# Exponentials and roundings of 1536 columns in the second pass of a self attention, in two PSUM buffers of three banks

### What is the reference?

```python
def fq_zero(x, bits=W_BITS):
    levels = 2.0 ** bits - 1.0
    delta = jnp.maximum(jnp.max(x), 1e-08) / levels
    q = jnp.clip(jnp.round(x / delta), 0.0, levels) * delta
    return x + jax.lax.stop_gradient(q - x)

def attention(x, ctx, Wq, Wk, Wv, Wo, bo, heads):      # heads = 20, dh = 16
    ...
    scores = jnp.einsum('bhnd,bhmd->bhnm', q, k) * dh ** (-0.5)
    w = jax.nn.softmax(scores, axis=-1)
    w = fq_zero(w)
    out = jnp.einsum('bhnm,bhmd->bhnd', w, v)
    out = out.transpose(0, 2, 1, 3).reshape(b, n, c)
    return out @ Wo + bo
```

### Which lines change?

The 1280 blocks of 512 score columns (four heads a step, 320 steps) are counted through as units. Three units make a run of 1536 columns that may span two steps; the 427th run has two. The same six PSUM banks are seen as two buffers of three banks; the exponential's output has 3 buffers of 1536 columns (4 of 1024 before), the rounded weights have 4 of 1536 (6 of 1024 before). A step ends one run or two, and VectorE rounds the first of them ahead of the step's other work and the second behind it.

```diff
--- before.py
+++ after.py
@@ -1192,8 +1192,10 @@
     arena = Arena(nc.arena, QKC * B * S + B * S // P * D // 2)
     zT, xn, xT = arena.sb([P, 3, S]), arena.sb([P, 2, D]), arena.sb([P, 2, 3, P])
     vs = st.sb("vs", [P, 2, GH, TB, 32], BF16)
-    w = st.sb("w", [P, 4, 1024])
-    wq = st.sb("wq", [P, 6, 1024], BF16)
+    UNITS, RUN, WRING, QRING = STEPS * B * GH, 3, 3, 4
+    RUNS = -(-UNITS // RUN)
+    w = st.sb("w", [P, WRING, RUN * 512])
+    wq = st.sb("wq", [P, QRING, RUN * 512], BF16)
     zs = st.sb("zs", [P, 2, S])
     later_x = st.sb("later_x", [P, TB, D])
     wo, bo = st.sb("wo", [P, 3, D]), st.sb("bo", [P, D])
@@ -1202,6 +1204,15 @@
     var, rstd, root = st.sb("var", [P, TB]), st.sb("rstd", [P, TB]), st.sb("root", [P, TB])
     SB = 3
     ps_s, ps_z, ps_o = st.ps("ps_keys", [P, SB, 1024]), st.ps("ps_z", [P, 512]), st.ps("ps_o", [P, 512])
+
+    ps_runs = ps_s.rearrange("p a n -> p (a n)").rearrange("p (r n) -> p r n", r=2)
+
+    def columns(run):
+        return 512 * min(RUN, UNITS - RUN * run)
+
+    def runs_of(step):
+
+        return [m for m in range(RUNS) if (min(RUN * m + RUN, UNITS) - 1) // GH == step]
 
     def ps_q(b, t):
 
@@ -1325,15 +1336,16 @@
                 qh, kt = divmod(u, TB)
                 if u == 0 and p == 0:
                     pe.wait_ge(loaded[n % 2], 16 + per_load * (n // 2))
-                m = 2 * step + p
-                if m >= SB:
-
-                    pe.wait_ge(exped, m - SB + 1)
                 for a in range(2):
                     h = 2 * p + a
-                    last = nc.tensor.matmul(ps_s[:, m % SB, a * 512:(a + 1) * 512], ks[n % 2][:, h, kt * P:(kt + 1) * P],
+                    m, place = divmod(GH * step + h, RUN)
+                    if place == 0 and m >= 2:
+
+                        pe.wait_ge(exped, m - 1)
+                    last = nc.tensor.matmul(ps_runs[:, m % 2, place * 512:(place + 1) * 512], ks[n % 2][:, h, kt * P:(kt + 1) * P],
                                             qs[n % 2][:, h, qh * 512:(qh + 1) * 512], start=True, stop=True)
-                last.then_inc(scored, 1)
+                    if 512 * (place + 1) == columns(m):
+                        last.then_inc(scored, 1)
 
             def product(step):
                 n, u = divmod(step, U)
@@ -1343,11 +1355,11 @@
                 if kt == 0 and step:
 
                     pe.wait_ge(copied, 2 * n + qh)
-                pe.wait_ge(rounded, 2 * step + 2)
+                pe.wait_ge(rounded, (GH * step + GH - 1) // RUN + 1)
                 for h in range(GH):
+                    m, place = divmod(GH * step + h, RUN)
                     last = nc.tensor.matmul(ps_z[32 * h:32 * h + 32, :], vs[:, n % 2, h, kt, :],
-                                            wq[:, (2 * step + h // 2) % 6, (h % 2) * 512:(h % 2 + 1) * 512],
-                                            start=kt == 0, stop=kt == TB - 1)
+                                            wq[:, m % QRING, place * 512:(place + 1) * 512], start=kt == 0, stop=kt == TB - 1)
                 last.then_inc(used, 1)
 
             def out(b, t, m):
@@ -1415,12 +1427,12 @@
 
         @block.scalar
         def _(act):
-            for n in range(2 * STEPS * B):
-                act.wait_ge(scored, n + 1)
-                if n >= 4:
-
-                    act.wait_ge(rounded, n - 3)
-                act.activation(w[:, n % 4, :], ps_s[:, n % SB, :], ACT.Exp).then_inc(exped, 1)
+            for m in range(RUNS):
+                act.wait_ge(scored, m + 1)
+                if m >= WRING:
+
+                    act.wait_ge(rounded, m - WRING + 1)
+                act.activation(w[:, m % WRING, 0:columns(m)], ps_runs[:, m % 2, 0:columns(m)], ACT.Exp).then_inc(exped, 1)
 
             for c, (_, size) in enumerate(CHUNKS):
                 keys = nc.context.kT[0][0:size, c, :].rearrange("p (b k) -> p b k", b=B)
@@ -1429,13 +1441,13 @@
 
         @block.vector
         def _(dve):
-            def round_weights(step, p):
-                n = 2 * step + p
-                dve.wait_ge(exped, n + 1)
-                if step >= 3:
-
-                    dve.wait_ge(used, step - 2)
-                dve.tensor_scalar(wq[:, n % 6, :], w[:, n % 4, :], MAGIC, MAGIC, ALU.add, ALU.subtract).then_inc(rounded, 1)
+            def round_weights(m):
+                dve.wait_ge(exped, m + 1)
+                if m >= QRING:
+
+                    dve.wait_ge(used, (RUN * (m - QRING) + RUN - 1) // GH + 1)
+                dve.tensor_scalar(wq[:, m % QRING, 0:columns(m)], w[:, m % WRING, 0:columns(m)], MAGIC, MAGIC, ALU.add,
+                                  ALU.subtract).then_inc(rounded, 1)
 
             def copy(n, qh):
                 dve.wait_ge(used, U * n + (qh + 1) * TB)
@@ -1515,8 +1527,8 @@
 
             for step in range(STEPS * B + END):
                 n, u = divmod(step, U)
-                if step < STEPS * B:
-                    round_weights(step, 0)
+                for m in runs_of(step)[0:1]:
+                    round_weights(m)
                 if u == 1 and 1 <= n <= NG:
                     copy(n - 1, 1)
                 if u == TB + 1 and n < NG:
@@ -1537,8 +1549,8 @@
                     q_largest(*tile)
                 if tile := due(step, queried_at, TURN_GAP):
                     q_copy(*tile)
-                if step < STEPS * B:
-                    round_weights(step, 1)
+                for m in runs_of(step)[1:]:
+                    round_weights(m)
 
 
 class OutWeights:
```

### Where does the old version spend its time?

How to read it: one execution, slowest core, us unless ns; L and a number is a source line. 1 busy time by engine, 2 the same in 40 slices (tenths; PEclk the granted TensorE clock), 3 DMA queues, 4 the chain that set the end, 5 groups by cost and what they waited for, 6 DMA issues and landing times. The chain is left out here.

```text
span 2529.4 us, 26196 instructions; the slowest of 8 cores (2517.0 to 2529.4 us)
## 1 busy us (share of the span) xinstructions
PE 1867.7 (74%) x8460; PEld 760.9 (30%) x8460; DVE 1861.5 (74%) x2632; ACT 1738.5 (69%) x2635; POOL 439.5 (17%) x490
## 2 busy tenths in 40 slices
PE   7989766566655555558889999996336996996686
PEld 5644311111110011011234343345004355323344
DVE  3963489999999999957799998996685112873415
ACT  3235289999999899979999999991773203464202
POOL 1221240220220223010010100101772003221001
PEclk9989899998999999979999999998558998998898
DMA  6130031111122122012222222210216002313000
GB/s 169 46 108 9 26 66 25 42 42 21 47 42 45 23 42 36 15 38 38 35 35 35 52 39 56 35 22 26 83 43 166 1 0 67 68 30 105 16 0 11
DMA packets 58670, 113.96 MB, mean 45 GB/s; under 512 B 11371, under 2 KB 43179, under 8 KB 53515
## 3 DMA queue, kind: packets, MB, share of 16 engines
q1 hardware_dynamic: 57735, 111.47, 19.3%
q10 hardware_dynamic: 800, 0.82, 0.1%
HBM read 78.22 MB, written 26.12 MB: 41 GB/s over the span
## 5 line engine op out<-in xcount | busy, mean ns | idle before, releaser
L1055 DVE TENSOR_REDUCE s1r_ntops<-s1m_ps_rows 128x1 f32<-128x1024 f32 x640 | 726.0, 1209 | 16.0 <-PE s1m_ps_rows L1023 16.0
L1076 ACT ACTIVATE s1m_ps_rows<-s1m_ps_rows,s1r_ntops 128x1024 f32<-128x1024 f32 x640 | 696.4, 1088 | 17.7 <-DVE s1r_ntops L1055 17.7
L1023 PE MATMUL s1m_ps_rows<-s1m_mks,s1m_mqs 128*128 128x512 bf16 x1280 | 390.6, 394 | 303.9 <-ACT s1m_ps_rows L1076 299.5
L1423 ACT ACTIVATE s1a_w<-s1a_ps_keys 128x1024 f32<-128x1024 f32 x640 | 593.5, 1124 | 20.0 <-PE s1a_ps_keys L1334 15.3
L1438 DVE TENSOR_SCALAR s1a_wq<-s1a_w 128x1024 bf16<-128x1024 f32 x640 | 436.3, 706 | 72.5 <-ACT s1a_w L1423 70.2
L1334 PE MATMUL s1a_ps_keys<-s_arena 128*128 128x512 bf16 x1280 | 375.0, 385 | 32.5 <-ACT s1a_w L1423 23.0
L1023 PEld LDWEIGHTS s1m_ps_rows<-s1m_mks,s1m_mqs 128*128 128x128 bf16 x1280 | 77.0, 98 | 619.0 <-ACT s1m_ps_rows L1076 599.4
L1348 PE MATMUL s1a_ps_z<-s1a_wq,s1a_vs 128*32 128x512 bf16 x1280 | 128.1, 391 | 33.7 <-DVE s1a_zs L1444 19.5
L1334 PEld LDWEIGHTS s1a_ps_keys<-s_arena 128*128 128x128 bf16 x1280 | 91.0, 98 | 192.6 <-ACT s1a_w L1423 117.5
L1076 ACT ACTIVATION_READ_ACCUMULATOR s1m_ps_rows<-s1m_ps_rows,s1r_ntops 128x1 f32 x640 | 123.4, 193 | 0.0
L2793 DVE TENSOR_REDUCE s2a_halves<-s2a_ps_m 128x1 f32<-128x512 f32 x160 | 99.6, 682 | 31.4 <-PE s2a_ps_m L2655 30.7
(11 more groups left out here) (331 smaller groups left out, 2799.8 us busy)
## 6 DMA issues: line engine op xcount, KB each, us to landing
s_arena<-ints SPq DMA_DIRECT2D x40, 384.0 KB, 12.8
ints<-s1m_stage SPq DMA_DIRECT2D x12, 768.0 KB, 7.9
s1m_mqs<-ints SPq DMA_DIRECT2D x20, 384.0 KB, 5.2
s1m_mks<-ints SPq DMA_DIRECT2D x20, 384.0 KB, 6.8
s1x_X<-in_x_dram SPq DMA_DIRECT2D x4, 1280.0 KB, 17.3
x<-s1x_X SPq DMA_DIRECT2D x4, 1280.0 KB, 11.3
s_arena<-s1a_zs SPq DMA_DIRECT2D x80, 64.0 KB, 5.6
exps<-k1s_e SPq DMA_DIRECT2D x8, 640.0 KB, 3.1
```

What stands on the lines that cost most here:

```text
L1023: last = nc.tensor.matmul(ps[:, q % RING, c * 512:(c + 1) * 512], qs[n % 2][:, h, t * P:(t + 1) * P], ks[n % 2][:, h, c * 512:(c + 1) * 51 ...
L1055: dve.tensor_reduce(ntops[:, m:m + 1], ps[:, place[m] % RING, :], AX_X, ALU.max, negate=True).then_inc(topped, 1)
L1076: act.activation(ps[:, q % RING, :], ps[:, q % RING, :], ACT.Exp, bias=ntops[:, n:n + 1], accum_out=sums[:, n:n + 1]).then_inc(exped, 1)
L1423: act.activation(w[:, n % 4, :], ps_s[:, n % SB, :], ACT.Exp).then_inc(exped, 1)
```

### What were the times without the change?

| | |
|---|---|
| time, median of 3 (lowest to highest) | 2537.09 us (2536.34 to 2602.38) |
| the profiled execution: time, span | 2531.04 us, 2529.4 us |
| spans of the eight cores | 2517.0 to 2529.4 us |
| stage of the change (first exponential to last rounding's start) | 1100.3 to 1711.8 us |
| busy in the whole span | PE 74%, DVE 74%, ACT 69%, POOL 17% |
| exponentials of the stage, L1423 | 640, 593.5 us busy |
| roundings, L1438 | 640, 436.3 us busy |
| scores, L1334 | 1280 matmuls, 375.0 us busy |
| products, L1348 | 1280 matmuls, 128.1 us busy |

### What was predicted before the run?

ScalarE was taken to set the pace, 640 exponentials holding it 593.5 us with none idle between. 36 us of work saved, some 27 given back, 9 gained: 2528 us, range 2502 to 2562.

### Did it help?

New time over old: 1.0194, so slower.

The changed kernel takes 2585.6 and 2586.5 us, against 2536.3 and 2537.1 before: 1.0194 times the time before (95% interval 1.0151 to 1.0238), about 49 us more. The forecast was 2528 us, with a range that ended at 2562. In some executions of every kernel the cores of one die show a lower granted clock and take some per cent longer; such executions are left out of all times and ratios.

The account below looks back on a forecast made before the run.

Parts of the forecast that it names:

- what waiting gives back: Stage where ScalarE sets the pace: coupling through two score buffers returns some 27 us of the 36 us of work saved.
- 36 us of work saved: ScalarE's exponentials: 427 wide ones take 547 to 568 us against 593.5, so 26 to 47 us less; 36 in the sum.
- The rounding takes about 960 ns, some 30 us less in all: VectorE's rounding of exponentials: one goes from 706 to about 960 ns, 213 fewer fixed costs, some 30 us less in all.
- In the first quarter 5.3 us for four exponentials against 5.5: First quarter, attention only: 0.2 us lost in four exponentials, 5.3 us against 5.5 before, 5 us gained.
- In the other three, 5.5 to 5.7 us for four exponentials, nothing or a few us lost, 6 us gained: Other three quarters: 0.4 us and more lost per four exponentials, against 5.5 to 5.6 before; VectorE-limited stretches gain some 6 us.
- three quarters of the stage lose 0.7 us a cycle: Strongest opposite case: layer norm work delays roundings, products hold back the free score buffer; 0.7 us per four exponentials, 2565 us.
- the product's wait: TensorE: one product in three steps waits for a rounding that begins only when the newest exponential ends.

### Why was the prediction wrong?

The change made the kernel 1.94% slower (2586 us for 2537), where the forecast was 2528 us and at most 2562. Its mechanism was right in kind, that the two wide score buffers tie the engines closer together; its two sizes, the work saved and what waiting gives back, were off, both to the kernel's favour, and the turnovers weren't in it. (A turnover is where the product of 512 queries is finished: VectorE copies it out, and the next product waits for that. It bears on 6 steps of each 16; the others are called plain here. A step is four blocks of 512 score columns.)

**The main cause of the loss.** The stage in question went from 611.7 to 657.1 us. ScalarE, which sets its pace, is kept waiting for scores. TensorE may refill a score buffer only when the exponential that reads it has ended, and with two buffers the refill must be done within one more exponential; but in its queue, which it works off in the order of the program, products, output and query matmuls stand ahead of the score blocks and between them. In the stretch looked at, a refill took about 1.5 us where three blocks in a row take 0.8 us. ScalarE's idle time for scores went from 15.3 to 56.3 us. Cutting TensorE's side matmuls to a third (partial sums) shortened the stage by 24 us in the changed kernel (657.1 to 633.3) and by 5 us in the kernel before (611.7 to 606.6): some 19 of the 45 us that the stage lost hang on them. Making the three blocks of a run without anything between, and copying finished products ahead of the wide rounding, brought 26 us back (631.3 us) with all work in place: about 15 in the plain steps and 11 in the turnover steps. No run has both measures, so how far the two numbers overlap isn't shown, nor what the last 20 us are made of. No run changed the number of score buffers alone (two of 1024 columns) either, so the count of buffers and the width of an exponential aren't told apart.

**"36 us of work saved": 10.** I put a column at 0.7 to 0.8 ns, and so the wide exponential at 1.28 to 1.33 us, and took 427 of them from the 593.5 us that the 640 narrow ones were busy. Exponentials that wait for nothing start every 1.331 us, those of 1024 columns every 0.904 us: a column costs (1.331 - 0.904) / 512 = 0.834 ns and an instruction 0.904 - 1024 x 0.000834 = 0.050 us. 640 x 0.904 = 579 us before and 427 x 1.331 = 568 us after are 10 us apart (578.6 - 568.3), not 26 to 47. So the wide exponential came out at the upper end of my range, in part by luck: the 0.92 us that I started from was too long (I took 1.12 us off a row of eight for its last exponential, which lasted 1.25) and the price of a column too low. Even at that end I had 15 us too many, because the 593.5 us already held 15 us of late starts, which weren't work saved. I had the slope of 0.8 in the rows and went below it because the short row was of another function. The Trainium skill's page "ScalarE: Activation LUTs", section "Step-by-step: what each stage is for", states 0.833 ns an element whatever the function; the trace agrees (0.834). Its page "Perfetto Trace Analysis", section "Optimizing Scalar/DVE Operations", puts ScalarE's fixed cost on PSUM at about 51 ns; the trace agrees with that too (50).

**"The rounding takes about 960 ns, some 30 us less in all": right in the first, 24 us in the second.** It took 970 ns, and the roundings' busy time fell from 436.3 to 412.3 us.

**"In the first quarter 5.3 us for four exponentials against 5.5": missed.** That quarter has attention alone, and lost 4.6 us (146.3 to 150.9) where I had 5 gained. Four exponentials at 1.331 us are 5.3 us at best, and the six narrow ones that they replace 5.4 (6 x 0.904), so not 5 us but under 3 could be gained in the 27 cycles of this quarter. Most of the loss is at the turnovers of the accumulator (1.86 to 1.97 us a step; plain steps 1.81 to 1.83), which I hadn't counted. There VectorE's copy of the finished product stands behind roundings of 0.96 us, the next product waits for the copy, and the scores stand behind the product; at one such place, later in the stage, ScalarE idled 2.12 us. The products' idle time for the copy was 19.5 us before and after alike: that with three narrow buffers there was more score work ahead to cover it is my reading, and no run shows it by itself. With whole runs and the copy ahead of the rounding the quarter took 146.1 us.

**"In the other three, 5.5 to 5.7 us for four exponentials, nothing or a few us lost, 6 us gained": the step that failed most.** Three plain steps (twelve blocks, so four wide exponentials) took 3 x 2.03 = 6.1 us against 3 x 1.87 = 5.6 before, three turnover steps 6.7 against 6.2; 41 us were lost in all. I had priced the side work as one short delay a cycle. In the stretch looked at, side matmuls stood before a run's first block and the product before its third. I also took "three quarters of the stage lose 0.7 us a cycle" (2565 us) for the worst case and put it down to VectorE's delayed roundings. Against the 5.3 us of four exponentials that wait for nothing, it was 0.8 us in plain steps and 1.4 at turnovers, but by TensorE's queue and the copy: TensorE's weight loads waited 58.7 us for roundings, no more than the 62.8 before, and with the product moved a step further back 26.4 us, and the kernel still took 1.0212 times the time before.

**The wide roundings.** I counted them as 30 us of VectorE's work saved, with no price but the product's wait. Alone, with three score buffers as before, they made the kernel 1.4% slower; the wide exponentials with two buffers alone 3.0%. Each of these kernels also pays for sizes that don't match, so the two can't be added, and how the change's loss splits between them isn't shown.

**The sum.** The stage's exponentials without any wait take 579 us before and 568 us after. What the stage spends beyond that went from 33 to 89 us. I had forecast 36 us saved and 27 given back; it was 10 saved and 56 given back.

### What carries over to other kernels?

Two buffers of three banks aren't three of two: before making an instruction wider from the same PSUM, work out how long TensorE has from the release of a buffer to its next use, and take off everything that its queue may hold in that time, side work too. If a wide unit is filled by several matmuls, make them one behind another, and put whatever releases the accumulator ahead of the long instructions on VectorE. Take the gain of fewer instructions from start to start where nothing is waited for, at both widths if a trace has them, and not from durations or busy time, nor from long rows that may hide late starts.

### What did the runs show of the hardware?

ScalarE's busy time hides late starts. An exponential of 1536 columns lasts 1.45 us, but the next can start 1.331 us after it; one that starts just as its predecessor ends shows no idle time and has lost 0.12 us. So 427 exponentials were busy 596.7 us where they take 568 us without a wait: some 28 us of late starts stand inside the busy time, beside the 65.8 us of idle time. The idle times of 0.36, 0.17 and again 0.36 us before exponentials of the changed kernel are what the Trainium skill's page "Perfetto Trace Analysis", section "Optimization Strategy", names as a possible sign of too few buffers. This case fits it: with TensorE's side matmuls cut to a third, ScalarE idled 39.1 us for scores with two wide buffers and 15.8 us with three narrow ones.
